# One transformer block on eight cores: single fp32 gate and up products, a residual kept in its bank, and a new split of the weights and of the work

## The chip, the cores and the metric

The kernel runs on the eight cores of one Trainium2 chip. Each core does the same program on its own eighth of the images, and nothing is exchanged between them. The time is the device time of the slowest core in microseconds (us), the median over several executions. Each core has a matrix engine (PE, with its weight loads shown as PEld), a vector engine (DVE), an activation engine (ACT), a general engine (POOL) and a queue engine (SP) that issues transfers.

## The reference

Each of 64 images of 3 x 96 x 96 is cut into 36 patches of 768 numbers. All arithmetic is fp32.

```python
h = concat(cls, patches @ W.T + b) + pos_enc            # (64, 37, 256)
xt = layernorm(layernorm(h))                            # the second one with ln_w, ln_b
prev = xt shifted by one token
K, V, R = (xt*m + prev*(1-m)) @ Wk.T / @ Wv.T / sigmoid(@ Wr.T)
S[t] = S[t-1] * sigmoid(time_decay) + K[t]
h = h + layernorm(h) + (R * (S * exp(time_first) + K) * V) @ Wo.T
u = fp4(layernorm(h))                                   # blocks of 16 along the last dim
a = silu(u @ fp4(w_gate).T) * (u @ fp4(w_up).T)         # inner width 704
out = h + fp4(a) @ fp4(w_down).T
```

`fp4` takes the largest magnitude of each block of 16, divides it by 6 for a scale, rounds to the grid 0, 0.5, 1, 1.5, 2, 3, 4, 6 and multiplies by the scale again. `h + layernorm(h)` is written as one scale and one offset per row.

## The kernel before

A core has 8 images of 37 tokens, 296 rows, in three tiles of 111, 121 and 64 rows (`COUNT`). Tile 0 is mixing group 0; tiles 1 and 2 are group 1, 185 rows wide. The gate and up weights are 1408 rows of 256 in 11 blocks of 128 rows, in four parts of 3, 3, 3 and 2 blocks (`W_PARTS`).

Nothing is scheduled at run time. Each engine has a list of calls written out by hand, runs it in order, and waits on semaphores. The order in those lists, and the list `BANK_JOBS` of which job uses which of the seven PSUM banks in which turn (an eighth bank holds small statistics), are the schedule. A job takes its bank when the job before it in that bank has freed it.

What has to be quantised to fp4 is cut into 17 units: units 0 to 3 are the gate and up parts, 4 and 5 the halves of the down weights (128 x 704), 6 to 8 the normed rows of the three tiles, 9 to 16 the hidden pieces (three for tiles 0 and 1, two for tile 2). A unit passes through nine steps:

- `block_max` (L703), `block_scale` (L710), `block_inverse` (L716), `scaled` (L722) on DVE;
- `magnitude` (L509) on ACT, with bf16 output;
- then `magic` (L730), `round_by_m` (L314) and `back_by_m` (L320), each on DVE or POOL, or in place of the three `round_fused` (L743) and `back_fused` (L749) on DVE;
- `dequant` (L326), a multiplication by the scale, on DVE or POOL.

A tile's way is: `embed` (L1041 adds the positions by a product with a selection matrix, L1047 are six products), statistics, `norm` and `residual` (ACT, L446 and L454), `turn_z` (PE transposes), `affine`, `own_part` on ACT and `mix` on DVE, `project` (L1068) for k, v and r, `scan`, `sum_and_key`, `times_value`, `times_receptance` on DVE (the last writes `rkv`, L827), `mix_out` (L1079 adds the residual `hu` by an identity product in a second bank, L1083 the product with Wo), statistics, `x_norm` (L491), the unit's quantisation, `turn_x` (L1092), gate and up products, `gate` and `hidden`, the hidden unit's quantisation, `turn_h`, `down` (L1182, L1186), `result`, store.

For tiles 0 and 1 `gate_up` (L1128) doesn't multiply fp32 by fp32. Both operands are cut into a high part that is rounded to the fp32r type and the rest, and three fp32r products are added: high by high, high by rest, rest by high. The transposed weights stand in a bank; ACT copies them three times: `weights_full` (L561, fp32, for tile 2), `weights_out` (L554, the high part), and, when PE has subtracted the high part from the bank by a product with minus the identity (`leave_rest`, L1209), `weights_rest` (L568, the rest). `x_out`, `leave_x_rest` (L1104) and `x_rest` (L527) do the same to the rows. Tile 2 has plain fp32 products in `gate_up_last` (L1144), two half-width ones beside each other.

`keep_busy` (L1027) issues products of the identity with itself, 37 in all, whose result nobody reads.

```python
for a, w in ((0, 0), (0, 1), (1, 0)):
    for k in range(KC):
        last = nc.tensor.matmul(both(ps[0:n, 0:2 * cn]), x_dqt[a][:, j, k, 0:n],
                                both(gu_t[w][:, k, :])[:, :, c0:c0 + cn], ...)
```

## Time and profile before

| | |
|---|---|
| time, median of 3 runs | 67.78 us (67.56 to 67.79) |
| span of the profiled execution, slowest core | 65.6 us (cores 65.1 to 65.6) |
| around the span: median less span | 2.2 us |
| PE busy | 59.1 us |
| DVE busy | 53.6 us |
| ACT busy | 42.4 us |
| POOL busy | 31.7 us |
| TensorE clock granted | full in all 40 slices |

The profile is of one execution, on the slowest core; its own time isn't given apart from its span, so the time around the span is taken from the median. A busy share tells how full an engine was, not what it waited for. The matrix engine's records are longer than the steps between them, since products overlap.

### The profile page before, as it was taken

The page shows a single profiled execution, that of the slowest core. Times are in us where ns is not written, and L with a number is a line of the kernel's source. Part 1 is how long each engine was busy: PE and PEld are TensorE (multiplying, and loading weights), DVE is VectorE, ACT ScalarE, POOL GpSimd, SP SyncE. Part 2 cuts the span into 40 slices and gives each one's busy share as a digit, 9 for nine tenths or more (in the row PEclk, how much of TensorE's full clock was granted, in tenths as well). Part 3 has the DMA queues.
Part 4 walks back from the last instruction along what each step waited for, and adds up shares of the span by engine and source line. Part 5 has one row for each costly group of instructions (what it writes and reads, how often), then busy time and mean ns, then how long its engine had stood idle before and what let it go on. Part 6 is the DMA issues. An engine that isn't in the chain of part 4 may idle for free. (4 is left out here: it accounts for less than half of the span.)

```text
span 65.6 us, 1195 instructions; the slowest of 8 cores (65.1 to 65.6 us)
## 1 busy us (share of the span) xinstructions
PE 59.1 (90%) x355; PEld 48.2 (73%) x355; DVE 53.6 (82%) x161; ACT 42.4 (65%) x108; POOL 31.7 (48%) x65
## 2 busy tenths in 40 slices
PE   0799999999999999969979987999999999999920
PEld 0799999878866798859956465789787266888800
DVE  0039899999989999999899997999989899997210
ACT  0761774007879969999999879974734867463100
POOL 5500000019518379817999797159697925700000
PEclk9999999999999999999999999999999999999999
DMA  0598999999951000000000000000000000000221
GB/s 0 178 189 222 298 290 298 327 316 315 347 225 46 0 0 5 0 5 0 5 0 0 0 0 0 10 0 0 0 0 0 0 0 0 0 10 5 69 76 40
DMA packets 2259, 5.38 MB, mean 82 GB/s; under 512 B 410, under 2 KB 972, under 8 KB 2124
## 3 DMA queue, kind: packets, MB, share of 16 engines
q1 hardware_dynamic: 2028, 5.25, 26.9%
q10 hardware_dynamic: 224, 0.04, 0.4%
q8 instruction: 3, 0.05, 0.3%
q14 instruction: 4, 0.03, 0.2%
HBM read 4.99 MB, written 0.30 MB: 81 GB/s over the span
## 5 line engine op out<-in xcount | busy, mean ns | idle before, releaser
L1027 PE MATMUL bank<-ident 128*128 128x128 f32 x74 | 12.2, 335 | 2.4 <-POOL cst L341 2.0
L1027 PEld LDWEIGHTS bank<-ident 128*128 128x128 f32 x74 | 11.7, 247 | 2.7 <-POOL cst L341 2.0
L326 POOL TENSOR_TENSOR gu_nat<-gu_nat,q_scale 128x768 f32<-128x768 f32 (+1 forms) x3 | 4.0, 1349 | 12.0 <-DVE gu_nat L749 11.9
L1047 PE MATMUL bank<-w_t,patch_t 128*111 128x256 f32 (+2 forms) x36 | 8.3, 379 | 0.0
L1128 PE MATMUL bank<-gu_t,x_dqt 128*111 128x512 f32 (+3 forms) x36 | 8.2, 380 | 0.0
L1068 PE MATMUL bank<-mixed,att_t 128*128 128x111 f32 (+1 forms) x48 | 7.0, 299 | 0.5 <-issue 0.5
L703 DVE TENSOR_REDUCE bank<-gu_nat 128x48 f32<-128x768 f32 (+1 forms) x4 | 3.5, 885 | 4.6 <-DMA gu_nat<-in_w_gate_up 4.6
L1128 PEld LDWEIGHTS bank<-gu_t,x_dqt 128*111 128x111 f32 (+1 forms) x36 | 6.2, 178 | 1.4
L1047 PEld LDWEIGHTS bank<-w_t,patch_t 128*111 128x111 f32 (+2 forms) x36 | 6.0, 165 | 1.8
L1068 PEld LDWEIGHTS bank<-mixed,att_t 128*128 128x128 f32 x48 | 6.6, 191 | 0.7 <-issue 0.7
L561 ACT ACTIVATE gu_full<-bank 128x384 f32<-128x384 f32 (+1 forms) x8 | 3.4, 468 | 4.1 <-PE bank L1198 4.1
L1182 PE MATMUL bank<-dn_t,h_dqt 128*111 128x256 f32 (+3 forms) x24 | 5.9, 382 | 0.0
L716 DVE RECIPROCAL bank<-q_scale 128x48 f32<-128x48 f32 (+9 forms) x17 | 5.2, 308 | 0.2
L509 ACT ACTIVATE q_abs<-gu_nat 128x768 bf16<-128x768 f32 (+1 forms) x4 | 3.1, 787 | 3.2 <-DVE gu_nat L722 3.2
L326 POOL TENSOR_TENSOR hid<-hid,q_scale 111x256 f32<-111x256 f32 (+3 forms) x6 | 3.6, 620 | 2.6 <-DVE hid L749 2.5
L1182 PEld LDWEIGHTS bank<-dn_t,h_dqt 128*111 128x111 f32 (+3 forms) x24 | 4.0, 179 | 0.9 <-ACT h_dqt L546 0.3
L546 ACT ACTIVATE h_dqt<-bank 128x222 f32<-128x222 f32 (+5 forms) x8 | 2.7, 353 | 2.9 <-PE bank L1157 2.9
L332 POOL TENSOR_TENSOR ln<-mv,cst 111x1 f32<-111x1 f32 (+2 forms) x6 | 2.1, 345 | 5.3 <-DVE mv L771 3.2
L536 ACT ACTIVATE silu<-bank 111x256 f32<-111x256 f32 (+5 forms) x8 | 2.8, 351 | 2.4 <-PE bank L1128 2.1
L475 ACT ACTIVATE mixed<-xt,vec 128x111 f32<-128x111 f32 (+1 forms) x12 | 3.9, 420 | 0.0
L789 DVE SCALAR_TENSOR_TENSOR mixed<-xt,one_minus,mixed 128x108 f32<-128x108 f32 (+1 forms) x12 | 3.7, 355 | 0.0
L722 DVE SCALAR_TENSOR_TENSOR gu_nat<-gu_nat,bank 128x768 f32<-128x768 f32 (+1 forms) x4 | 3.5, 881 | 0.1
(103 smaller groups left out, 139.5 us busy)
## 6 DMA issues: line engine op xcount, KB each, us to landing
gu_nat<-in_w_gate_up SPq DMA_DIRECT2D x3, 384.0 KB, 6.1
att_t<-in_w_mix SPq DMA_DIRECT2D x1, 1024.0 KB, 14.6
w_t<-in_w_embed SPq DMA_DIRECT2D x2, 384.0 KB, 8.8
dn_nat<-in_w_down SPq DMA_DIRECT2D x1, 704.0 KB, 12.7
patch_t<-in_patches SPq DMA_DIRECT2D x1, 363.0 KB, 10.9
patch_t<-in_patches SPq DMA_DIRECT2D x1, 333.0 KB, 7.3
gu_nat<-in_w_gate_up SPq DMA_DIRECT2D x1, 256.0 KB, 14.5
patch_t<-in_patches SPq DMA_DIRECT2D x1, 192.0 KB, 12.6
```

The source lines that it names most:

```text
L326: engine.tensor_tensor(blocks(v), blocks(v), q_scale[u][0:n, :].unsqueeze(2).broadcast_to([n, nb, BLK]), ALU.mult).then_inc(s_q[u], 1)
L475: nc.scalar.activation(mixed[:, m, k, lo:hi], xt[:, k, lo:hi], ACT.Copy, scale=vec[:, m, k:k + 1]).then_inc(s_mix, 1)
L561: nc.scalar.activation(gu_full[:, k, lo:hi], banks[bank][:, 0:hi - lo], ACT.Copy).then_inc(s_full, 1)
L703: nc.vector.tensor_reduce(q_max[u][0:n, :], blocks(value[u]), AX.X, ALU.max, apply_absolute_value=True).then_inc(s_q[u], 1)
L716: nc.vector.reciprocal(q_inv[u][0:n, :], q_scale[u][0:n, :]).then_inc(s_q[u], 1)
L722: nc.vector.scalar_tensor_tensor(v, v, -BELOW_ONE, q_inv[u][0:n, :].unsqueeze(2).broadcast_to([n, nb, BLK]), ALU.mult, ALU.mult).then_inc( ...
L789: nc.vector.scalar_tensor_tensor(own, prev, one_minus[:, m, k:k + 1], own, ALU.mult, ALU.add).then_inc(s_mixed, 1)
L1027: nc.tensor.matmul(banks[bank][:, 0:P], ident[:, :], ident[:, :], start=True, stop=True)
L1047: last = nc.tensor.matmul(ps[0:n, 0:C], patch_t[:, at:at + n], w_t[:, c, :], start=False, stop=(c == FC - 1))
L1068: last = nc.tensor.matmul(ps[:, d * w:(d + 1) * w], att_t[:, m, k, d * P:(d + 1) * P], mixed[:, m, k, lo:hi], start=(k == 0), stop=(k == K ...
L1128: last = nc.tensor.matmul(both(ps[0:n, 0:2 * cn]), x_dqt[a][:, j, k, 0:n], both(gu_t[w][:, k, :])[:, :, c0:c0 + cn], start=(a == w == k == ...
L1182: last = nc.tensor.matmul(ps[0:n, 0:C], h_dqt[0:rows, j, at, t0:t0 + n], dn_t[0:rows, c, :], start=begin, stop=end)
```

## The change

- **Single products.** `gate_up` multiplies fp32 by fp32 (`x_full` by `gu_full`), once instead of three times. `weights_out`, `weights_rest`, `leave_rest`, `x_rest`, `leave_x_rest` and the negative identity go. `weights_full` frees the bank.
- **Residual.** ACT writes the residual into the bank of the embedding instead of into `hu`, and `mix_out` adds the product with Wo there. The identity products go; `em` banks stay taken until `keep_residual`.
- **Third tile.** Its products up to `mix_out` are 66 rows wide instead of 64 (`ROWS`), two of them padding. Its normed rows are folded: 128 partitions x 128 instead of 64 x 256, so the unit's steps are half as long, and one transpose does for two.
- **Parts** of 2, 3, 3 and 3 blocks instead of 3, 3, 3 and 2.
- **Positions** are loaded as 80 rows instead of 74 and multiplied in before the patches land (`place`), for all three tiles.
- **Engines.** `block_scale` of units 0, 4, 8, 12, 15 and 16 goes to POOL, and which engine does which step of a unit changes for many units.
- **Fillers** are 21 instead of 37, none after the first embedding.
- **Loads** in the order gate-up 0, 1, 2, positions, embedding weights a, patches 0, embedding weights b, patches 1, gate-up 3, patches 2, mixing, down (before: gate-up 0, 1, patches 0, embedding a, positions, embedding b, gate-up 2, patches 1, down, patches 2, mixing, gate-up 3).
- All lists and `BANK_JOBS` are new. Some semaphores that counted over tiles are one for each tile now.

```diff
-W_PARTS = [(0, 3), (3, 6), (6, 9), (9, NU)]
+W_PARTS = [(0, 2), (2, 5), (5, 8), (8, NU)]
+ROWS = COUNT[:LAST] + [HALF + 2]
+SCALED_BY_POOL = (0, 4, 8, 12, 15, 16)
 def residual(j):
-    nc.scalar.activation(hu[0:n, j, :], banks[bank][0:n, 0:C], ACT.Identity,
-                         scale=ln1[0:n, j, 5:6], bias=ln1[0:n, j, 3:4]).then_inc(free[bank], 1)
+    nc.scalar.activation(banks[bank][0:n, 0:C], banks[bank][0:n, 0:C], ACT.Identity,
+                         scale=ln1[0:n, j, 5:6], bias=ln1[0:n, j, 3:4]).then_inc(s_hu[j], 1)
 def mix_out(j):
-    nc.tensor.matmul(ps[0:n, 0:C], ident[0:n, 0:n], hu[0:n, j, :], start=True, stop=False)
     for k in range(KC):
-        last = nc.tensor.matmul(ps[0:n, 0:C], rkv[g][:, k, at:at + n], att_t[:, 3, k, :],
-                                start=False, stop=(k == KC - 1))
+        last = nc.tensor.matmul(banks[bank][0:n, 0:C], rkv_flat[g][:, k * w + at:k * w + at + n],
+                                att_t[:, 3, k, :], start=False, stop=(k == KC - 1), skip_group_check=True)
 def gate_up(j, p):
-    for a, w in ((0, 0), (0, 1), (1, 0)):
-        for k in range(KC):
-            last = nc.tensor.matmul(both(ps[0:n, 0:2 * cn]), x_dqt[a][:, j, k, 0:n],
-                                    both(gu_t[w][:, k, :])[:, :, c0:c0 + cn], ...)
+    for k in range(KC):
+        last = nc.tensor.matmul(both(ps[0:n, 0:2 * cn]), x_full[:, j, k, 0:n],
+                                both(gu_full[:, k, :])[:, :, c0:c0 + cn],
+                                start=(k == 0), stop=(k == KC - 1))
 # POOL's list after constants() and selection()
-dequant(1) ln1(0) ln1(1) ln1(2) back(2) dequant(2) ln3(0) back(3) round(4) dequant(3) back(4)
-ln3(1) dequant(4) ln3(2) dequant(7) back(5) dequant(5) round(10) dequant(8) back(10) round(9)
-dequant(10) back(9) dequant(9) dequant(11) dequant(12) dequant(14) dequant(13)
+scale(0) round(0) back(0) dequant(1) dequant(0) ln1(0) back(2) ln1(1) ln1(2) dequant(2) round(3)
+ln3(0) scale(4) back(3) dequant(3) round(6) back(6) dequant(6) ln3(1) back(4) ln3(2) scale(8)
+dequant(4) dequant(5) round(8) back(8) dequant(8) round(9) scale(12) back(9) round(10) back(10)
+dequant(9) dequant(10) round(13) dequant(12) scale(16) scale(15) dequant(13) dequant(15)
+round(16) back(16)
 # PE's list up to the products of tile 1
-fillers(29) embed(0) turn_weights(0) embed(1) leave_rest(0,0) turn_z(0) embed(2) leave_rest(0,1)
-fillers(2) project(0,k) turn_z(1) project(0,v) project(0,r) turn_z(2) turn_weights(1) mix_out(0)
-turn_weights(2) project(1,r) project(1,k) project(1,v) leave_rest(1,0) fillers(1) leave_rest x3
-mix_out(1) mix_out(2) turn_weights(3) turn_x(0) fillers(2) leave_rest x2 leave_x_rest(0)
-gate_up(0,*) turn_x(1) fillers(3) leave_x_rest(1) gate_up(1,*)
+fillers(16) place(0) place(1) place(2) fillers(5) embed(0) embed(1) turn_weights(0) turn_z(0)
+embed(2) project(0,k) project(0,r) project(0,v) turn_z(1) turn_z(2) turn_weights(1) mix_out(0)
+project(1,k) project(1,v) project(1,r) turn_weights(2) mix_out(1) mix_out(2) turn_x(0)
+turn_weights(3) gate_up(0,*) turn_x(1) gate_up(1,*)
```

## Rows read from the trace of the kernel before

**Rows 1.** The page, its head and part 1: engine, busy us, share, instructions.

```profile
span 65.6 us, 1195 instructions; the slowest of 8 cores (65.1 to 65.6 us)
PE 59.1 (90%) x355; PEld 48.2 (73%) x355; DVE 53.6 (82%) x161; ACT 42.4 (65%) x108; POOL 31.7 (48%) x65
```

**Rows 2.** Windows: stretch and length, then PE, PEld, DVE, ACT, POOL busy.

```profile
26.62:40.63 14.01, 12.38 (x70) 9.57 (x69) 12.86 (x41) 13.30 (x34) 10.93 (x14) 1.00 0.00 1
42.25:60.20 17.95, 17.95 (x106) 13.65 (x105) 16.80 (x66) 10.75 (x33) 10.43 (x14) 1.00 0.00 1
```

**Rows 3.** The chain that ended last: start, us, what.

```profile
40.65 4.03 PE bank L1128 x18
...
45.84 3.96 PE bank L1128 x18
...
61.25 1.49 PE bank L1186 x24
```

**Rows 4.** Groups by line and form, PE: busy us, mean ns of one.

```profile
L1128 PE MATMUL bank<-gu_t,x_dqt 128*121 128x512 f32 x12 | 3.0, 403 | 0.0
...
L1209 PE MATMUL bank<-gu_t,minus 128*128 128x384 f32 x6 | 2.2, 422 | 0.0
...
L1144 PE MATMUL bank<-gu_full,x_full 128*64 128x512 f32 x8 | 1.9, 605 | 0.0
...
L1128 PE MATMUL bank<-gu_t,x_dqt 128*121 128x384 f32 x6 | 1.2, 341 | 0.0
...
L1079 PE MATMUL bank<-hu,ident 121*121 121x256 f32 x2 | 0.6, 380 | 0.0
```

**Rows 5.** Timeline of SP, two issues of loads: start, us, instruction.

```profile
1.68 0.43 SPq L273 DMA_DIRECT2D patch_t<-in_patches  x1
...
3.00 0.34 SPq L277 DMA_DIRECT2D w_t<-in_w_embed  x1
```

**Rows 6.** The page, parts 2 and 6: transfers by slice; issue to landing, tile 0's patches.

```profile
DMA  0598999999951000000000000000000000000221
...
patch_t<-in_patches SPq DMA_DIRECT2D x1, 333.0 KB, 7.3
```

**Rows 7.** Tile w_t: its two loads, issue to landing.

```profile
DMA to landing us min/median/max: 8.2/8.8/9.4
```

**Rows 8.** Timeline of PE: first embedding, first projection, first turn of normed rows.

```profile
12.06 2.76 PE L1047 MATMUL bank<-w_t,patch_t 128*111 128x256 f32 x12
...
22.69 1.04 PE L1068 MATMUL bank<-mixed,att_t 128*128 128x111 f32 x8
...
38.67 0.41 PE L1092 MATMUL bank<-ident,u 111*128 111x111 f32 x2 [0.29 <-DVE u L326]
```

**Rows 9.** Groups by line and form, ACT.

```profile
L554 ACT ACTIVATE gu_t<-bank 128x384 fp32r<-128x384 f32 x6 | 2.8, 520 | 0.0
...
L568 ACT ACTIVATE gu_t<-bank 128x384 fp32r<-128x384 f32 x6 | 2.7, 481 | 0.0
```

**Rows 10.** Groups by line and form, DVE.

```profile
L743 DVE SCALAR_TENSOR_TENSOR gu_nat<-q_abs,gu_nat 128x768 f32<-128x768 bf16 x2 | 1.9, 948 | 0.0
...
L730 DVE TENSOR_SCALAR q_abs<-q_abs 128x704 bf16<-128x704 bf16 x2 | 0.7, 334 | 0.0
```

**Rows 11.** Timeline of DVE: an addition, and the mixed rows of groups 0 and 1.

```profile
19.26 0.96 DVE L314 TENSOR_TENSOR gu_nat<-gu_nat,q_abs 128x768 f32<-128x768 f32 x1
...
26.21 0.39 DVE L827 SCALAR_TENSOR_TENSOR rkv<-r_sb,bank 128x222 f32<-128x222 f32 x1
...
34.49 0.54 DVE L827 SCALAR_TENSOR_TENSOR rkv<-r_sb,bank 128x370 f32<-128x370 f32 x1
```

**Rows 12.** Timeline of POOL.

```profile
19.41 0.86 POOL L332 TENSOR_TENSOR ln<-mv,cst 121x1 f32<-121x1 f32 x1 [2.06 <-DVE mv L771]
...
24.43 1.65 POOL L320 TENSOR_TENSOR gu_nat<-q_abs,gu_nat 128x768 f32<-128x768 bf16 x1
```

**Rows 13.** Groups by line and form, POOL.

```profile
L326 POOL TENSOR_TENSOR u<-u,q_scale 64x256 f32<-64x256 f32 x1 | 0.6, 615 | 0.0
```

More of the change, by code:

```diff
@@ L182, in build @@
         group = lambda name: [sb(f"{name}{g}", [P, KC, WIDTH[g]]) for g in range(len(GROUPS))]
-        r_sb, s_sb, sk_sb, rkv = (group(n) for n in ("r_sb", "s_sb", "sk_sb", "rkv"))
+        r_sb, s_sb, sk_sb = (group(n) for n in ("r_sb", "s_sb", "sk_sb"))
+        rkv_flat = [sb(f"rkv{g}", [P, KC * WIDTH[g] + ROWS[LAST] - HALF]) for g in range(len(GROUPS))]
         h2 = sb("h2", [P, TILES, C])
@@ L190, in build @@
         u2 = sb("u2", [P, TILES, C])
-        x_dqt = [sb(f"x_dqt{part}", [P, LAST, KC, X_WIDTH], F32R) for part in range(2)]
-        x_full = sb("x_full", [P, KC, HALF])
+        x_full = sb("x_full", [P, TILES, KC, P])
         silu = sb("silu", [P, TILES, INNER])
@@ L597, in _ @@
             magnitude(1)
+            magnitude(2)
+            norm(0)
+            residual(0)
+            affine(0)
             weights_full(0, 0)
[L599 to L611 removed]
@@ L905, in _ @@
-            block_inverse(3)
-            times_receptance(0)
-            scaled(4)
-            scaled(3)
+            magic(2)
+            embed_stats(0)
+            others()
+            embed_mean(0)
+            embed_variances(0)
+            block_max(3)
+            block_scale(3)
+            round_by_m(2)
+            embed_stats(1)
+            block_inverse(3)
+            embed_mean(1)
+            scaled(3)
+            embed_variances(1)
+            mix(0, 0)
+            mix(0, 2)
@@ L909, in _ @@
+            embed_stats(2)
+            embed_mean(2)
+            embed_variances(2)
+            mix(0, 1)
+            magic(3)
+            scan(0)
+            sum_and_key(0)
+            times_value(0)
+            block_max(5)
+            times_receptance(0)
+            block_max(4)
+            mix(1, 0)
             mixing_stats(0)
-            mix(1, 2)
             mixing_mean(0)
-            mix(1, 0)
             mixing_variance(0)
             mix(1, 1)
-            magic(3)
-            round_by_m(3)
@@ L941, in _ @@
             scaled(7)
-            magic(5)
-            round_by_m(5)
+            round_fused(5)
             round_fused(7)
             back_fused(7)
+            dequant(7)
+            back_fused(5)
             block_max(8)
+            hidden(0, 1)
+            block_inverse(8)
             hidden(0, 0)
-            block_scale(8)
-            hidden(0, 1)
+            scaled(8)
+            block_max(10)
+            hidden(0, 2)
+            magic(8)
             block_max(9)
-            block_inverse(8)
@@ L952, in _ @@
-            block_max(10)
+            block_max(11)
+            block_scale(9)
+            block_scale(11)
             block_scale(10)
-            scaled(8)
+            block_inverse(9)
+            block_inverse(11)
+            scaled(9)
             block_inverse(10)
-            hidden(0, 2)
+            hidden(1, 0)
+            magic(9)
+            scaled(11)
             scaled(10)
-            block_scale(9)
-            block_max(11)
-            round_fused(8)
-            magic(10)
@@ L962, in _ @@
-            back_fused(8)
-            block_inverse(9)
-            hidden(1, 0)
-            block_scale(11)
-            scaled(9)
             block_max(12)
             hidden(1, 1)
-            block_scale(12)
-            magic(9)
+            round_fused(11)
+            magic(10)
+            back_fused(11)
+            hidden(1, 2)
+            block_inverse(12)
             block_max(13)
-            block_inverse(11)
-            hidden(1, 2)
+            scaled(12)
+            dequant(11)
@@ L1001, in _ @@
             round_fused(15)
+            dequant(14)
             back_fused(15)
-            scaled(16)
-            dequant(15)
-            round_fused(16)
-            back_fused(16)
+            result(0)
+            magic(16)
             dequant(16)
-            result(0)
             result(1)
@@ L1090, in turn_x @@
                 ps, done = take("xt", j)
+                if j == LAST:
+                    nc.tensor.transpose(ps[:, 0:P], u2[:, j, 0:P], ident[:, :]).then_inc(done, 1)
+                    return
                 for k in range(KC):
@@ L1137, in gate_up_last @@
                 pe.wait_ge(free[bank], used + 1)
-                pe.wait_ge(s_full, KC * len(W_PARTS))
+                for part in range(len(W_PARTS)):
+                    for k in range(KC):
+                        bank, used = bank_of("wt", part, k)
+                        pe.wait_ge(free[bank], used + 1)
                 ps, done = take("gu", j, p)
```

511 lines of the change are left out of this document (212 added, 299 removed), and 14 rows, old and new, of the table BANK_JOBS.

## The prediction, made before the changed kernel had run

> **What bounds the kernel now.** I read the page first. Its engines' shares [rows 1] show PE nearly full and DVE close behind, and no engine with room to spare but POOL. PE's share is inflated: it holds 37 filler products and records that overlap. So I read the windows next [rows 2], to see who is full in which stage. In the middle stage (26.6 to 40.6 us) ACT has 13.3 of 14.0 us, DVE 12.9, POOL 10.9, and PE only 12.4 with fillers in it: ACT sets the pace there, copying the weights three times, and DVE with it. In the last stage (42 to 60 us) PE has no gap at all and DVE 16.8 of 17.95: they are tied. Then the chain of waits [rows 3]: it runs through PE from the first gate and up product at 40.65 almost without a break to the last down product, which ends at 62.74. The time of the end is therefore the time at which the gate and up products begin, plus what PE does after it, as long as DVE keeps up. The timelines of PE, DVE, ACT and POOL give the stations that I follow below.
>
> **What the edits cost each engine.**
>
> PE, added: a gate and up product of 512 columns. The nearest row is tile 2's fp32 product of 512 columns: eight records in 1.9 us, two halves side by side, so four steps of some 0.47 us [rows 4]. A fp32 product is two such records. Per tile that is 8 records of 512 columns and 4 of 384 (three quarters of it): 8 x 0.45 + 4 x 0.34 = 5.0 us against 4.03 and 3.96 now [rows 3]; for the fp32r products one record of 512 columns costs 3.0/12 = 0.25 us and one of 384 1.2/6 = 0.20 [rows 4]. Both tiles: +1.9 us. The lower bound is +1.6 (0.43 a record), the upper one takes the row's mean of 605 ns for each record, nothing overlapping: 8 x 0.605 + 4 x 0.45 = 6.6 a tile, +5.3 in all. I take 1.9, since the 605 ns belong to records that overlap two deep and their steps are what counts.
>
> PE, removed: the eight products with minus the identity, 2.2 us for the six wide ones [rows 4] and some 0.5 for the narrow; four of the rows' kind, some 0.6; three identity products of the residual, 0.6 each [rows 4] or about 0.45 as steps: 1.4; two selection products that now lie ahead of the patches, 0.9; eight fillers behind the first embedding, 0.25 each: 2.0. Together 7.6 off, 1.9 on: PE has 5.7 us less to do after 12 us. It can't give all of it back, because the fillers and part of the rest filled waits.
>
> ACT, removed: six copies L554 and six L568, 2.8 and 2.7 us [rows 9], their four narrow ones, two of the rows and the negative identity, about 2.4 more: 8 us. In the middle stage about 6 of them. The third tile's norm is cut in two instructions, +0.3. Writing the residual to a bank instead of memory has no row; between 0.1 less and 0.2 more for each of three. I take 0; both ends move the sum by less than 0.6.
>
> DVE: a step of 768 columns is 0.948 us [rows 10], some 0.32 for 256 columns. Unit 0 loses three of them and gets one `magic` (0.33 or less [rows 10]): -2.5. Unit 3 loses its rounding, -0.65. Unit 6 loses three of 256 columns and gets a short one, -0.85. Unit 8 loses two and has the rest at half length, -1.0. Units 13, 15 and 16 together -0.8, six block scales -0.9. Unit 4 gets a rounding, +0.9, unit 5 two fused steps for two, one of them short, +0.55; units 7, 11 and 14 a `dequant`, +0.8. Sum -4.5 us, of which 2.5 before 17 us, about 0.3 in the middle and 1.8 in the last stage.
>
> POOL: a step of 768 columns is 1.65 us [rows 12], one of 256 columns 0.62 [rows 13]. It gets unit 0 (3.2), unit 3's rounding and wider part (2.5), unit 6 (2.0), unit 8 at 128 columns (0.5 net), steps of 13, 15 and 16 (1.9), six scales (between nothing and 0.86 each [rows 12]; I take 0.25, 1.5 in all), and loses 4.8. Sum +6.8: 31.7 becomes some 38.5. POOL becomes an engine on the path.
>
> **A rule against it.** The one addition on DVE that lies beside a step of POOL, at 19.26 beside 19.41, takes 0.96 us [rows 11, 12], against 0.948 for the same length with POOL idle [rows 10]: no contention is seen. The Trainium skill (GPSIMD Engine Reference, Specifications) says that POOL shares its memory interfaces with VectorE, with contention when a VectorE instruction has two SBUF inputs, as these have. By the row the 6.8 us moved cost DVE nothing; by the rule they would lengthen its steps, which is the contention rival below.
>
> **The loads.** The embedding begins at 12.06 [rows 8] behind 29 fillers, when tile 0's patches had landed (1.68 + 7.3 = 9.0 us [rows 5, 6]) and its second weights were about to (3.0 + 9.4 = 12.4 [rows 5, 7]). In the new order the two have 1821 and 2205 KB ahead of and in them instead of 1101 and 1943. At the pace between those two landings, 842 KB in 3.4 us, the patches land at 11.9 and the weights at 13.4, just ahead of the half of the embedding that wants them. PE reaches that point at 12.0 (16 fillers, three selection products, 5 fillers). So the first embedding starts as before; if the pace is less by a tenth it starts 1 us later. The Trainium skill (DMA: Bandwidth & Descriptors, Why a DMA increments its semaphore by 16 and not by 1) says that a load is spread over the largest number of DMA engines, 16 at most, that divides its rows: 2 for 74 rows, 16 for 80. By that rule the second weights would land up to 1 us earlier than my 13.4, which would change nothing as the first half takes until then. The down weights come last, at 21.6 us like all transfers now [rows 6]; their first use is at 24, so nothing waits.
>
> **Station by station.**
> 1. First projection: 22.69 [rows 8]. Off the way from 12.06: two selection products 0.9, two L1209 0.65, two fillers 0.45, two transposes fewer 0.2; but the transpose of z then waits 0.4 for statistics and norm. It starts at 20.9 to 21.1: 1.6 ahead.
> 2. Group 0's mixed rows: 26.21 [rows 11]. DVE has mixing, scan and two products in a row with one `block_max` of 0.9 between: 25.3, 0.9 ahead. PE waits some 0.7 for it.
> 3. Group 1: `own_part` no longer sits behind copies of the weights; its first projection starts 1.9 ahead, and the rows at 34.49 [rows 11] come at 32.4, 2.1 ahead. `mix_out(1)` and `(2)` are shorter by 0.9 of identity products: 3.0 ahead.
> 4. `turn_x(0)` at 38.67 [rows 8]: DVE's `magic(6)` ends at 33.2, POOL rounds, takes back and scales, 0.75 + 0.67 + 0.62, to 35.2: 3.4 ahead. POOL has `back(3)` and `dequant(3)` in front of that, to 32.8, so 0.4 in hand. ACT copies parts 2 and 3, then x: gate and up from 36.7 instead of 40.65, 3.9 ahead. One product more per step takes 1.0 back: tile 0 ends at 41.7 instead of 44.68, 3.0 ahead.
> 5. Tile 1's rows are late next: DVE has units 4, 5 and 7 in a row, and `turn_x(1)` comes at 41.5, its copy at 42.4. Gate and up of tile 1 run 42.4 to 47.4, against 49.80 (45.84 + 3.96): 2.4 ahead.
> 6. The tail: PE's list from there has the same products less one transpose, 12.8 us against 12.94. DVE from `back_fused(5)` on has 1.8 us less than in the window from 42.25 [rows 2] and ends at 58.0. PE ends at 60.1 against 62.74.
>
> That is -2.6 us. Such a walk counts every handover at its shortest; six handovers at 0.05 give back 0.3: -2.3. Against the profiled execution: 65.6 - 2.3 = 63.3 span, plus the 2.2 around it: **65.5 us**, from a median of 67.78 (span 65.6 [rows 1]).
>
> **The rivals.**
> - *As above, 0.50:* 65.5, its own range 64.7 to 66.3.
> - *POOL or DVE late in the middle, gain halved, 0.20:* for it speaks that POOL has 0.4 us in hand before unit 6, and that DVE does units 4, 5 and 7 ahead of `turn_x(1)`. Each 1 us of lateness at `turn_x(1)` is 1 us at the end: 66.7 (66.3 to 67.4).
> - *PE's waits of stations 2 and 5 go too, 0.12:* 1.3 us more: 64.2.
> - *POOL becomes the bound, slower, 0.08:* its steps for unit 6 come behind the wide unit 3. The walk has 2.3 us of gain and 0.7 between tile 0's products and tile 1's, so it is slower from the point where tile 0's products begin later than 39.7, 3.0 us behind the walk. Unit 3's steps on POOL (1.65 + 1.65 + 1.5) fully exposed are 4.8 us; less the 0.4 in hand 4.4 late, 1.4 slower: 69.2. Against it: `magic(3)` should be done by 23, long before.
> - *Contention of POOL and DVE, 0.04:* a DVE step with two memory inputs takes twice its time under the 6.8 us moved. About half of DVE's steps are such: 3.4 us on an engine that bounds, against 2.3 gained: 68.9. The Trainium skill (GPSIMD Engine Reference, Specifications) speaks for it. The addition of 0.96 us speaks against it.
> - *Single products cost their full 605 ns, 0.03:* +3.4 us on PE in its own stage: 68.9.
> - *The change does nothing, since DVE was the bound all along, 0.03:* 67.8. DVE's 4.5 us less speak against it.
>
> **How the numbers follow.** Within 0.5% (0.34 us) this kernel's measurement can't tell a change. Faster by more: 0.50 + 0.20 + 0.12 = 0.82. Same: 0.05, the last case and the edge of the halved one. Slower: 0.13. The range 64.3 to 67.5 leaves out the slower cases and about half of the 64.2 one, together near 0.2.
>
> **What the profile after would show.** L1128 as 24 records of about 0.45 us a step and 5.0 us a tile; the first embedding at 12.0 to 12.3; `rkv` of group 1 at 32.4; gate and up from 36.7 and, for tile 1, from 42.4; ACT down to some 35 us busy, DVE 49, POOL 38 to 39; no gap of PE over 0.3 us after 47. Wrong would make it: POOL holding `dequant(6)` beyond 36, loads pushing the embedding to 13, or a tail in which PE waits for `dequant` of the hidden units, where DVE and PE are tied to within 0.5 us.

## The result, and the profile of the changed kernel

The changed kernel takes 65.04 us, the median of five executions, against 67.75 us. Four of the five lie between 64.88 and 65.09; the fifth took 69.84 with a mean granted clock of 0.86 on two cores, a slow state that a kernel can fall into and that this ratio and those below leave out. The ratio is 0.9627, with a 95% interval of 0.9595 to 0.9658. The profiled execution took 64.96 us for a span of 63.1. Forecast were 65.5 us and a span of 63.3.

The page of the changed kernel, head and part 1 (answers to [rows 1]):

```profile
span 63.1 us, 1047 instructions; the slowest of 8 cores (61.9 to 63.1 us)
...
PE 54.3 (86%) x292; PEld 38.6 (61%) x292; DVE 50.3 (80%) x151; ACT 36.7 (58%) x90; POOL 39.5 (63%) x79
```

The granted clock is full in all 40 slices. ACT has 5.7 us less than before, DVE 3.3 less, POOL 7.8 more. Next the same two windows as [rows 2], of the changed kernel:

```profile
26.62:40.63 14.01, 12.69 (x60) 8.24 (x59) 13.65 (x43) 11.01 (x25) 10.81 (x16) 1.00 0.00 1
42.25:60.20 17.95, 17.84 (x104) 11.08 (x103) 15.14 (x57) 9.31 (x28) 12.20 (x20) 1.00 0.04 12
```

The first window is now DVE's (13.65 of 14.01), with ACT 2.3 us lighter. In the second PE still has almost no gap (17.84 of 17.95), and DVE is 1.7 us lighter.

The timeline of PE with the stations of the walk (start, us, instruction, idle time and what ended it). It answers to [rows 3, 8]; line 1023 is the embedding, 1009 `place`, 1044 `project`, 1069 `turn_x`, 1088 `gate_up`, 1149 the last down products:

```profile
8.84 1.52 PE L1009 MATMUL bank<-pos,select 74*111 74x256 f32 x6 [0.91 <-DMA pos<-in_positions]
...
11.76 5.68 PE L1023 MATMUL bank<-w_t,patch_t 128*111 128x256 f32 x24 [0.29 <-DMA patch_t<-in_patches]
...
20.97 3.01 PE L1044 MATMUL bank<-mixed,att_t 128*128 128x111 f32 x24
...
35.12 0.41 PE L1069 MATMUL bank<-ident,u 111*128 111x111 f32 x2 [0.39 <-POOL u L329]
...
36.26 5.12 PE L1088 MATMUL bank<-gu_full,x_full 128*111 128x512 f32 x12
...
42.05 4.99 PE L1088 MATMUL bank<-gu_full,x_full 128*121 128x512 f32 x12 [0.46 <-ACT x_full L550]
...
58.62 1.53 PE L1149 MATMUL bank<-dn_t,h_dqt 128*64 128x128 f32 x24
```

Gate and up begin 4.4 us earlier than before (36.26 against 40.65), each tile's products take 1.0 to 1.1 us more, and PE ends at 60.19 (the chain's last row is 58.70 with 1.49 us) instead of 62.74. That is 2.55 us ahead, and the span is 2.5 us shorter.

The rows of DVE that answer to [rows 11], the mixed rows of the two groups (start, us, instruction):

```profile
25.43 0.38 DVE L807 SCALAR_TENSOR_TENSOR rkv<-r_sb,bank 128x222 f32<-128x222 f32 x1
...
32.09 0.54 DVE L807 SCALAR_TENSOR_TENSOR rkv<-r_sb,bank 128x370 f32<-128x370 f32 x1
```

### The profile page after: what moved, and what is told of

It reads as the page before. It is cut to its first block, busy times and chain, and to the rows that moved or that the text cites. A ratio compares the mean times of both kernels' runs of the same rounds, so it can differ in the third digit from the quotient of the medians.

```text
span 63.1 us, 1047 instructions; the slowest of 8 cores (61.9 to 63.1 us)
## 1 busy us (share of the span) xinstructions
PE 54.3 (86%) x292; PEld 38.6 (61%) x292; DVE 50.3 (80%) x151; ACT 36.7 (58%) x90; POOL 39.5 (63%) x79
## 4 chain that ended last, share of the span: by engine, by line
DVE 44%; PE 16%; ACT 10%; DMA 9%; POOL 8%; issue 7%; SPq 1%; DVEq 0%; ACTq 0%
DMA gu_nat<-in_w_gate_up 9%; DVE bank L686 5%; PE bank L1023 4%; DVE bank L696 4%; ACT q_abs L541 3%; DVE gu_nat L702 3%; PE bank L1044 3%; DVE q_abs L710 3%; DVE mixed L769 3%; DVE hid L702 3%; PE bank L1145 3%; DVE hid L832 3%; PE bank L1149 2%; DVE q_scale L336 2%; ACT xt L490 2%
## 5 line engine op out<-in xcount | busy, mean ns | idle before, releaser
L1088 PE MATMUL bank<-gu_full,x_full 128*111 128x512 f32 (+3 forms) x24 | 10.1, 563 | 0.5 <-ACT x_full L550 0.5
L997 PE MATMUL bank<-ident 128*128 128x128 f32 x42 | 7.2, 348 | 2.0 <-POOL cst L351 2.0
L997 PEld LDWEIGHTS bank<-ident 128*128 128x128 f32 x42 | 7.0, 261 | 2.1 <-POOL cst L351 2.0
L1088 PEld LDWEIGHTS bank<-gu_full,x_full 128*111 128x111 f32 (+1 forms) x24 | 4.1, 180 | 5.6 <-issue 4.3
L317 POOL TENSOR_TENSOR gu_nat<-gu_nat,q_abs 128x512 f32<-128x512 f32 (+1 forms) x2 | 2.8, 1400 | 3.3 <-DVE q_abs L710 3.3
L541 ACT ACTIVATE q_abs<-hid 111x256 bf16<-111x256 f32 (+5 forms) x8 | 3.1, 387 | 2.8 <-DVE hid L702 2.7
L323 POOL TENSOR_TENSOR gu_nat<-q_abs,gu_nat 128x768 f32<-128x768 bf16 (+1 forms) x3 | 4.5, 1491 | 0.2
L1161 PE MATMUL bank<-ident,gu_nat 128*128 128x128 f32 x22 | 3.5, 280 | 1.2 <-ACT r_sb L509 0.7
L329 POOL TENSOR_TENSOR hid<-hid,q_scale 111x256 f32<-111x256 f32 (+2 forms) x5 | 3.2, 641 | 1.9 <-DVE hid L729 1.8
L710 DVE TENSOR_SCALAR q_abs<-q_abs 111x256 bf16<-111x256 bf16 (+6 forms) x10 | 3.2, 323 | 1.1 <-ACT q_abs L541 0.9
## 6 DMA issues: line engine op xcount, KB each, us to landing
att_t<-in_w_mix SPq DMA_DIRECT2D x1, 1024.0 KB, 13.3
patch_t<-in_patches SPq DMA_DIRECT2D x1, 192.0 KB, 10.5
```

Of the source, the lines that this page charges most:

```text
L323: engine.tensor_tensor(v, q_abs[u][0:n, :], v, ALU.subtract).then_inc(s_q[u], 1)
L329: engine.tensor_tensor(blocks(v), blocks(v), q_scale[u][0:n, :].unsqueeze(2).broadcast_to([n, nb, BLK]), ALU.mult).then_inc(s_q[u], 1)
L541: nc.scalar.activation(q_abs[u][0:n, :], value[u], ACT.Abs, scale=MAGIC).then_inc(s_q[u], 1)
L710: nc.vector.tensor_scalar(q_abs[u][0:n, :], q_abs[u][0:n, :], 1.5 * MAGIC, None, ALU.max).then_inc(s_q[u], 1)
L997: nc.tensor.matmul(banks[bank][:, 0:P], ident[:, :], ident[:, :], start=True, stop=True)
L1088: last = nc.tensor.matmul(both(ps[0:n, 0:2 * cn]), x_full[:, j, k, 0:n], both(gu_full[:, k, :])[:, :, c0:c0 + cn], start=(k == 0), stop=(k ...
```

## The experiments

All ratios are to the kernel before, run on the same chip. "Undo" means the changed kernel with one part taken back; what it costs is the difference of its ratio to 0.9627, times 67.75 us.

**1. Single products alone.** The kernel before with `gate_up` as single fp32 products; the copies `weights_out`, `weights_rest`, `x_rest`, the negative identity and the `leave_*` products are gone. All else is as before.

```diff
-for a, w in ((0, 0), (0, 1), (1, 0)):
-    for k in range(KC):
-        last = nc.tensor.matmul(..., x_dqt[a][...], both(gu_t[w][:, k, :])[...], ...)
+for k in range(KC):
+    last = nc.tensor.matmul(..., x_full[:, j, k, 0:n], both(gu_full[:, k, :])[...], ...)
-weights_out(part, k); leave_rest(part, k); weights_rest(part, k); leave_x_rest(j); x_rest(j)
```

> The kernel before with single fp32 gate and up products alone: the high and rest copies, the products with minus the identity and the three-product sum are out, every list is otherwise as before, fillers and all. If the gain of the whole change is the relief of ACT (14 weight copies and 2 row copies fewer, some 7 us), the gate and up products start 1.5 us or more earlier than 40.65 and the time falls to 66.5 to 67.2 in spite of 1.9 us more products. If DVE's list held the middle stage, they start only 0.5 to 1 us earlier (turn_x(0) at 38.2 or later), and the longer products eat that: 67.6 to 68.6, no gain or a loss.

Measured: 67.91 us, ratio 1.0044 (1.0013 to 1.0074). The timeline of PE of this kernel, and then a window of 12.9 us (columns as in [rows 2]) of the kernel before and of this one:

```profile
38.59 0.41 PE L1067 MATMUL bank<-ident,u 111*128 111x111 f32 x2 [0.29 <-DVE u L326]
...
39.52 4.98 PE L1099 MATMUL bank<-gu_full,x_full 128*111 128x512 f32 x12
```

```profile
26.62:39.52 12.90, 11.65 (x68) 9.10 (x66) 12.15 (x37) 12.19 (x32) 10.11 (x12) 1.00 0.00 1
```

```profile
26.62:39.52 12.90, 11.27 (x61) 8.09 (x59) 12.20 (x38) 9.32 (x24) 10.41 (x12) 1.00 0.00 1
```

ACT's busy time in that window falls from 12.2 to 9.3 us; DVE's stays (12.15, 12.20). Yet `turn_x(0)` comes at 38.59, against 38.67 in [rows 8], and it still waits for DVE. Gate and up start 1.1 us earlier (39.52 against 40.65), by the products and copies that are gone between `turn_x(0)` and there. Both tiles' products then take 1.9 us more, of which the missing product between the tiles gives back some 0.4. So ACT did not set the pace of this stretch. DVE's list did.

**2. The same without the fillers behind the first embedding.**

```diff
-keep_busy(2, "r", 0)
-keep_busy(1, "wo", 1)
-keep_busy(2, "gu", 0, 1)
-keep_busy(3, "gu", 1, 1)
```

> The same, and the eight fillers behind the first embedding are left out too. If they only filled waits, it equals the run with fillers within 0.3 us, the granted clock full. If PE was on the path where they stand, it is 0.3 to 1.0 us faster. If the clock needs them, some slices show a lower clock and it is slower.

Measured: 67.96 us, ratio 1.0023 (0.999 to 1.0056), no different from experiment 1. The granted clock is full in all 40 slices of the slowest core, 0.992 to 1.0 as the mean of the others. So the clock does not need the late fillers, and no gain by leaving them out is shown. In the profiled executions the first projection starts 0.4 us earlier without them (22.22 against 22.60) and then waits for DVE; of the 2.0 us that the prediction took off PE for them, no more than that lay on the path.

**3. Undo the residual in its bank.** ACT writes `hu` in memory, and an identity product puts it back into the bank.

```diff
-nc.scalar.activation(banks[bank][0:n, 0:C], banks[bank][0:n, 0:C], ACT.Identity, ...)
+nc.scalar.activation(hu[0:n, j, :], banks[bank][0:n, 0:C], ACT.Identity, ...)
+nc.tensor.matmul(banks[bank][0:n, 0:C], ident[0:n, 0:n], hu[0:n, j, :], start=True, stop=True)
```

> The changed kernel, but the residual goes to memory and into the bank by an identity product again, in the same bank, ahead of the product with Wo. My walk has PE waiting 0.4 to 0.7 us ahead of mix_out(0) and none ahead of mix_out(1) and (2), while turn_x(0) waits for POOL at 35.1: so 0.9 us more PE work is hidden there and the time rises by 0.0 to 0.3 us (65.0 to 65.4). Rival: PE is on the path from mix_out(1) on, then +0.9 us, 65.9.

Measured: 65.40 us, ratio 0.9666 (0.9627 to 0.9704): 0.26 us more than the changed kernel by the ratios, whose intervals overlap. Three identity products, each 0.45 us as a step, hide for the most part. How much shows isn't settled: in its profiled execution gate and up start 0.63 us later (36.89 against 36.26), of which 0.2 was there before the first identity product (`turn_z(0)` at 18.26 against 18.07).

**4. Contention by itself.** A program that computes no part of the model. DVE does four kinds of step on 512 columns: alone, beside a row of POOL additions, and beside a row of POOL's one-column steps.

```diff
+nc.vector.tensor_tensor(v[i], in_a, in_b, ALU.add)                              # two fp32 inputs in memory
+nc.vector.scalar_tensor_tensor(v[i], in_h, 1.5, in_a, ALU.max, ALU.add)         # bf16 and fp32 in memory
+nc.vector.scalar_tensor_tensor(v[i], in_a, 1.5, bank, ALU.mult, ALU.mult)       # one in memory, one in a bank
+nc.vector.tensor_scalar(h[i], in_h, 1.5, None, ALU.max)                         # one bf16 input
+nc.gpsimd.tensor_tensor(p[i], pin_a, pin_b, ALU.add)                            # POOL, twelve beside them
```

> No part of the model: DVE's four kinds of step of 512 columns (two fp32 inputs in memory; one bf16 and one fp32 input in memory; one input in memory and one in a bank; one bf16 input in memory), three of each, first with POOL idle, then beside POOL's two-input additions of 512 columns back to back, then beside POOL's one-column steps. The output is not the model's. If the two engines exclude each other for steps with two inputs in memory, DVE's first two kinds take up to a whole POOL step more (0.69 becomes 1.3 or more) and POOL's one-column steps (0.19 alone) last as long as the DVE step beside them (0.6 to 0.9), while the kind with an input in a bank stays as alone. If there is no contention, as I held in the prediction, all take the same in all three.

Groups by line and form of this program (busy us, mean ns of one):

```profile
L208 POOL TENSOR_TENSOR p_beside<-pin_a,pin_b 128x512 f32<-128x512 f32 x12 | 17.6, 1499 | 0.1
L211 POOL TENSOR_TENSOR one_beside<-small_in 128x1 f32<-128x1 f32 x40 | 8.8, 263 | 0.1
L176 DVE SCALAR_TENSOR_TENSOR v_beside<-in_h,in_a 128x512 f32<-128x512 bf16 x3 | 5.1, 1744 | 0.0
L208 POOL TENSOR_TENSOR p_alone<-pin_a,pin_b 128x512 f32<-128x512 f32 x4 | 4.9, 1260 | 7.6 <-DVE h_alone L182 7.6
L173 DVE TENSOR_TENSOR v_beside<-in_a,in_b 128x512 f32<-128x512 f32 x3 | 4.0, 1397 | 5.7 <-POOL one_alone L211 5.7
L182 DVE TENSOR_SCALAR h_beside<-in_h 128x512 bf16<-128x512 bf16 x3 | 3.3, 1159 | 0.0
...
L173 DVE TENSOR_TENSOR v_alone<-in_a,in_b 128x512 f32<-128x512 f32 x3 | 1.9, 685 | 0.0
...
L179 DVE SCALAR_TENSOR_TENSOR v_alone<-in_a,bank 128x512 f32<-128x512 f32 x3 | 1.9, 677 | 0.0
L179 DVE SCALAR_TENSOR_TENSOR v_beside<-in_a,bank 128x512 f32<-128x512 f32 x3 | 1.9, 674 | 0.0
...
L182 DVE TENSOR_SCALAR h_alone<-in_h 128x512 bf16<-128x512 bf16 x3 | 0.7, 282 | 0.0
L211 POOL TENSOR_TENSOR one_alone<-small_in 128x1 f32<-128x1 f32 x4 | 0.6, 193 | 0.0
```

A DVE step with two inputs in memory takes twice its time and more beside POOL's additions (685 to 1397 ns, 681 to 1744), a bf16 step with one input four times (282 to 1159), and one that has an input in a bank nothing more (677, 674). POOL's additions pay too, 1260 to 1499 ns in the mean of all twelve. POOL's one-column steps are held up the other way round: the six that lie wholly beside DVE's steps with two inputs in memory take 644 to 699 ns, as long as the DVE step beside them (684 to 688), and those beside the steps with an input in a bank 186 to 190, as alone. The contention that the prediction denied exists.

**5. Undo the 80 rows of positions.**

```diff
-POS_ROWS = 80
+POS_ROWS = 74
```

> The changed kernel with the positions loaded as 74 rows, as before. If a load runs on the largest number of DMA engines up to 16 that divides its rows (2 for 74, 16 for 80), the positions and the loads queued behind them on those two engines land later: positions 1 to 2 us later than 8.8, second embedding weights 0.5 to 1 us later than 11.7, and the first embedding ends 0.4 to 1 us later; the end moves by 0.2 to 0.8 us (65.2 to 65.8). Rival: the number of rows doesn't matter, all within 0.1 us.

Measured: six executions from 66.55 to 68.67 us, median 68.25. The ratio, 0.9885 (0.9845 to 0.9924), is taken from two of them, 66.55 and 66.81 us, in which one core has a mean granted clock of 0.974 and the others of 0.994 or more. It is 1.7 us more than the changed kernel, where 0.2 to 0.8 were expected. In the other four, 68.20 to 68.67 us, one or two cores have 0.949; what those cost beyond the 1.7 is not explained here. The timeline of PE, the clock row and two of the cores, of the execution with 66.81:

```profile
10.25 1.52 PE L1009 MATMUL bank<-pos,select 74*111 74x256 f32 x6 [3.08 <-DMA pos<-in_positions]
11.61 2.29 PE L997 MATMUL bank<-ident 128*128 128x128 f32 x10
13.69 6.04 PE L1023 MATMUL bank<-w_t,patch_t 128*111 128x256 f32 x24
```

```profile
PEclk9999999558999999999999999999999999999999
```

```profile
core 0: 64.9 us, clock 0.974
...
core 5: 62.3 us, clock 1.000
```

The positions are there 1.4 us later (10.25 against 8.84); over the eight cores the selection products start at 9.3 to 10.6 instead of 8.2 to 8.8. PE has been idle for 3.08 us by then, and on core 0 the granted clock falls to about half, the lower of its two levels (1.2 and 2.4 GHz), for two slices: the same five fillers (ten records) take 2.29 us instead of 1.28. The other cores kept the clock and end up to 2.6 us before core 0, core 7 too, where PE was idle for 2.81 us at the same place. The Trainium skill (DMA: Bandwidth & Descriptors, Why a DMA increments its semaphore by 16 and not by 1) says that a load goes over the largest number of engines, 16 at most, that divides its rows, so 2 for 74 rows; the direction of the measurement agrees.

**6. Undo the move of unit 6 to POOL.** DVE does the normed rows of tile 0 in fused steps.

```diff
 # POOL's list
-round(6) back(6) dequant(6)
 # DVE's list
-magic(6) inverse(4) scaled(4)
+round_fused(6) inverse(4) back_fused(6) dequant(6) scaled(4)
```

> The changed kernel with unit 6 rounded, taken back and scaled on DVE as before (two fused steps and the multiplication) instead of on POOL. If POOL's three steps (2.0 us) are what turn_x(0) waits for, turn_x(0) comes 0.7 us earlier than 35.12, but DVE's later units (4, 5, 7) come 1.0 us later, so turn_x(1) comes at 42 and the time is 0.3 to 0.8 us longer (65.3 to 65.8). Rival: DVE has slack there, then it is faster by up to 0.5.

Measured: 66.14 us, ratio 0.9799 (0.9773 to 0.9824), 1.2 us more than the changed kernel, where 0.3 to 0.8 were expected. The timeline of PE:

```profile
34.60 0.35 PE L1068 MATMUL bank<-ident,u 111*128 111x111 f32 x2
...
36.70 0.55 PE L1160 MATMUL bank<-ident,gu_nat 128*128 128x128 f32 x3 [1.42 <-ACT gu_full L572]
37.08 5.11 PE L1087 MATMUL bank<-gu_full,x_full 128*111 128x512 f32 x12
```

`turn_x(0)` is 0.5 us earlier, as DVE is quicker at a step than POOL. But tile 0's gate and up start 0.8 later, since PE then waits 1.42 us for ACT's copy of the weights, and tile 1's at 42.87 instead of 42.05. The copy is late because of DVE: with unit 6 on it, DVE comes to `scaled(4)` at 34.18 instead of 33.25, ACT's `magnitude(4)` waits for that (35.10 instead of 34.28), and the copies stand behind it in ACT's list. POOL as the engine of unit 6 is right although it is the slower one, as it leaves DVE's list free.

**7. Undo the parts.**

```diff
-W_PARTS = [(0, 2), (2, 5), (5, 8), (8, NU)]
+W_PARTS = [(0, 3), (3, 6), (6, 9), (9, NU)]
```

> The changed kernel with weight parts of 3, 3, 3 and 2 blocks instead of 2, 3, 3 and 3, everything else as it is. The first part's steps get 0.35 us longer each and lie in the start chain (DVE's first maximum to magic(2) ahead of the first statistics), and the first part lands 0.5 us later. If that chain sets the first norm, as the chain of waits of the changed kernel says, the first norm comes 0.5 to 1.2 us later and the time rises by 0.3 to 1.0 (65.3 to 66.0). If the first embedding sets it, nothing changes, or the shorter last part gains 0.2.

Measured: 68.85 us, ratio 1.0191 (1.016 to 1.0222). This one part, taken back, costs 3.8 us, more than the whole change gains; 0.3 to 1.0 were expected. The timelines of DVE, POOL, ACT and PE, and the clock row, of this kernel:

```profile
11.28 1.92 DVE L723 SCALAR_TENSOR_TENSOR gu_nat<-q_abs,gu_nat 128x768 f32<-128x768 bf16 x1
...
16.47 0.97 DVE L710 TENSOR_SCALAR q_abs<-q_abs 128x768 bf16<-128x768 bf16 x1 [0.91 <-ACT q_abs L541]
```

```profile
10.74 1.65 POOL L323 TENSOR_TENSOR gu_nat<-q_abs,gu_nat 128x768 f32<-128x768 bf16 x1
14.28 2.95 POOL L329 TENSOR_TENSOR gu_nat<-gu_nat,q_scale 128x768 f32<-128x768 f32 x2 [1.89 <-DVE gu_nat L729]
...
19.23 0.86 POOL L342 TENSOR_TENSOR ln<-ln 111x2 f32<-111x2 f32 x1
```

```profile
20.12 0.56 ACT L472 ACTIVATE z<-bank,ln 111x256 f32<-111x256 f32 x1 [3.69 <-POOL ln L342]
```

```profile
20.74 0.41 PE L1032 MATMUL bank<-ident,z 111*128 111x111 f32 x2 [2.58 <-ACT z L472]
20.98 4.44 PE L1023 MATMUL bank<-w_t,patch_t 128*66 128x256 f32 x12
```

```profile
PEclk9999999999999559999999999999999999999997
```

A first part of 768 columns makes POOL's two steps 1.65 us each instead of 1.15, and they now reach into DVE's `round_fused(1)`: 1.92 us where it takes 0.96 with POOL idle. DVE is 1.6 us late at `magic(2)` (16.47 against 14.90), which takes 0.97 beside POOL's scaling. The first tile's statistics stand behind it, and its norm on ACT starts 2.67 us later than in the changed kernel (20.12 against 17.45). 0.6 us of that is the larger first part itself (DVE's step at 11.28 started at 10.68 in the changed kernel). The other 2.1 are three steps that are longer beside a step of the other engine: `round_fused(1)` by 0.96, `magic(2)` by 0.43 (0.54 in the changed kernel) and POOL's small step at 19.23, beside an addition of DVE, by 0.67 (0.19 there). So most of the delay is contention.

PE waits 2.58 us for the norm, and behind that wait the cores 0 and 7 have the lower clock: the third tile's embedding takes 4.44 us against 2.75. The wait alone does not decide it, as all eight cores wait for 2.41 to 2.59 us here and six keep the clock. In the other executions between one and seven cores have a mean clock of 0.975 or less.

**8. Undo the two padding rows of the third tile.**

```diff
-ROWS = COUNT[:LAST] + [HALF + 2]
+ROWS = list(COUNT)
```

> The changed kernel with the third tile 64 rows wide instead of 66 up to mix_out (padding unused). In the trace of before the 64-wide products take the same time, except some 0.05 to 0.1 us where a 64-wide run follows a wider one. If that is all, +0.0 to +0.2 us (65.0 to 65.2), below what can be told. Rival: narrow products wait for the array at each change of width, and it is 0.5 us or more slower.

Measured: 65.29 us, ratio 0.9664 (0.9627 to 0.9701). The interval overlaps that of the changed kernel; a worth of the 66 rows is not shown.

**9. The first tile's statistics ahead of `magic(2)` on DVE.**

```diff
-magic(2) embed_stats(0) others() embed_mean(0) embed_variances(0)
+others() embed_stats(0) embed_mean(0) embed_variances(0) magic(2)
```

> The changed kernel with one change in DVE's list: the first embedding's statistics, mean and variances, with the small step of the mixing factors ahead of them, come before magic(2) instead of behind it. In the changed kernel's trace DVE stands idle 0.91 us for ACT's magnitude(2) while the embedding is ready at 14.7, and has almost no other gap until 56. If DVE's list is the bound of the changed kernel, filling this gap gives 0.2 to 0.5 us (64.5 to 64.9). Rival: PE or ACT set the middle, then 0.0.

Measured: 64.92 us (64.40 to 65.74), ratio 0.9584 (0.9527 to 0.9641). The statistics start at 14.84 instead of 15.36, and `magic(2)` takes 0.36 us instead of 0.54, no longer beside POOL's `dequant`. But in the profiled execution cores 2 and 3 have a mean granted clock of 0.982. The shortest execution of all, 64.40 us, is here, but the interval overlaps that of the changed kernel, so that it is faster is not shown.

**10. Undo the fold of the third tile's normed rows.** 64 partitions x 256 again.

```diff
-return u2[:, j, 0:P], P, XB // KC
+return u2[0:COUNT[j], j, :], COUNT[j], XB
```

> The changed kernel with the third tile's normed rows as 64 x 256 again instead of folded to 128 x 128: unit 8's steps twice as long on DVE (0.4 us more in all) and POOL (0.6 us more), one ACT instruction instead of two (0.3 us less), two transposes. If DVE is the bound: +0.3 to +0.7 us (65.3 to 65.8). If POOL's unit 8 sits on the way to turn_x(2), up to +1.

Measured: 65.54 us, ratio 0.9712 (0.9666 to 0.9758), 0.57 us more by the ratios. The timelines of POOL and of PE show where:

```profile
45.23 0.67 POOL L315 TENSOR_TENSOR u<-u,q_abs 64x256 f32<-64x256 f32 x1
...
46.72 0.61 POOL L327 TENSOR_TENSOR u<-u,q_scale 64x256 f32<-64x256 f32 x1
```

```profile
47.38 0.34 PE L1058 MATMUL bank<-ident,u 64*128 64x64 f32 x2 [0.35 <-POOL u L327]
```

The three steps take 0.67, 0.67 and 0.61 us. In the changed kernel they take 0.43, 0.43 and 0.40 us and the turn comes at 46.87, straight behind tile 1's products. PE has no slack in this stage, so the 0.5 us goes to the end.

**11. 74 rows again, and eight fillers more.** It tells the late landing from the clock.

```diff
-POS_ROWS = 80
+POS_ROWS = 74
-keep_busy(8, "em", 2)
+keep_busy(16, "em", 2)
 place(0)
```

> The changed kernel with positions of 74 rows, and eight fillers more ahead of them, so that PE is busy until they land. With 74 rows PE stood idle 3.1 us on core 0 and the granted clock of that core fell to half for two slices; the other cores kept theirs and were 0.3 us longer than with 80. If the fall of the clock is what costs 1.5 of the 1.8 us, this gives it back: 65.2 to 65.6. If the late landing costs it, it stays near 66.7.

Measured: 65.49 us, ratio 0.9697 (0.9663 to 0.9731). The embedding starts at 12.76 (11.76 in the changed kernel, 13.69 in experiment 5), and no core's mean clock is under 0.992 in the profiled execution (0.981 is the lowest of the other five). Of the 1.7 us of experiment 5, the fillers give back 1.3 (ratio 0.9885 to 0.9697); 0.45 remain. The late landing explains them, but the fillers themselves hold PE to 10.5, so the two are not told apart.

**12. Parts of 3, 3, 3 and 2, and eight fillers ahead of `turn_z(0)`.**

```diff
-W_PARTS = [(0, 2), (2, 5), (5, 8), (8, NU)]
+W_PARTS = [(0, 3), (3, 6), (6, 9), (9, NU)]
 turn_weights(0)
+keep_busy(8, "zt", 0)
 turn_z(0)
```

> The changed kernel with parts of 3, 3, 3 and 2 blocks, and eight fillers where PE stood idle 2.6 us ahead of the first turn of normed rows. The clock of two cores fell there, and those two ended 1.6 us behind the others (67.0 and 66.6 against 64.8 to 65.4). With fillers all cores should keep the clock: 67.2 to 67.6. What then stays above 65.04, some 2.4 us, is the later first norm (20.1 against 17.45), of which POOL's and DVE's longer steps for unit 0 and DVE's doubled fused step beside POOL are the parts. Rival: the clock has nothing to do with it, 68.9 as without fillers.

Measured: 67.38 us, ratio 0.9988 (0.9959 to 1.0016). The timeline of PE of this kernel:

```profile
17.96 1.95 PE L997 MATMUL bank<-ident 128*128 128x128 f32 x16
20.70 0.41 PE L1032 MATMUL bank<-ident,z 111*128 111x111 f32 x2 [0.80 <-ACT z L472]
20.95 2.75 PE L1023 MATMUL bank<-w_t,patch_t 128*66 128x256 f32 x12
```

All eight cores have the full clock in this profile, 0.992 or more in every execution, and the third embedding is back at 2.75 us. DVE's step beside POOL is as long as in experiment 7 (1.93 us). So of the 3.8 us of experiment 7 about 1.4 was the clock (ratio 1.0191 to 0.9988) and 2.4 (0.9988 to 0.9627) is the first tile's norm, most of it contention: its turn comes at 20.70 against 18.07, 2.6 us later, and the end is 2.4 later.

## Why the prediction came out, and where it failed

The time lay within its range, and PE's stations, with PE's end 2.6 us ahead, are those of the trace (2.55). Two reasons given on the way were wrong, and that they did no harm was in part luck. Point by point:

- **Products: right.** 24 records, the 16 of 512 columns 600 to 604 ns each in the mean, that overlap, 5.12 and 4.99 us a tile against a forecast of 5.0. The rival that each costs its whole record is out.
- **The walk: right to 0.5 us at every station.** First embedding 11.76 (12.0 to 12.3 forecast), first projection 20.97 (20.9 to 21.1), group 0's mixed rows 25.43 (25.3), group 1's 32.09 (32.4), `turn_x(0)` 35.12 (35.2) behind POOL's `dequant(6)`, gate and up 36.26 (36.7), tile 1's 42.05 (42.4), end 60.19 (60.1). The loads came as forecast: tile 0's patches at 11.8 (11.9), the second weights at 13.2 (13.4). But POOL had 0.1 us in hand before unit 6 and not 0.4 (its `dequant(3)` ends at 32.79, DVE's `magic(6)` at 32.87), so the halved gain, given 0.20, was nearer than it looked.
- **The tail: 0.35 us too short.** 13.15 us lie between the end of tile 1's products (42.05 + 4.99 = 47.04) and PE's end, 12.8 were forecast; that tile 1 ended 0.36 earlier than the forecast 47.4 cancelled it, by luck.
- **The allowance of 0.3 us for handovers: not needed.** The walk's span without it is 63.0, the measured one 63.1. The rest of the 0.46 us between 65.5 and 65.04 lies around the span: 1.9 us in the profiled execution against the 2.2 taken.
- **Busy sums: sized a little low.** ACT 36.7 (forecast 35), DVE 50.3 (49), POOL 39.5 (38 to 39). A block scale on POOL took 0.31 us in the mean, not 0.25. Without the copies ACT's busy time is 6.0 us less (42.4 to 36.4, experiments 1 and 2), not 8, and in the window of experiment 1 2.9, where about 6 were forecast for the middle stage.
- **The residual in a bank: right that it is cheap.** It takes 0.51 to 0.54 us; into memory it took 0.55 to 0.57. But the identity products that it saves, 1.4 us of PE, were worth 0.26 at the end (experiment 3).

**The step that failed: "no contention is seen", and so, by the row, "the 6.8 us moved cost DVE nothing".** The evidence was misread. [Rows 11, 12] show DVE's addition undisturbed at 0.96 us, but in the same rows POOL's one-column step beside it takes 0.86 us, where POOL does the same step in 0.19 at other times. That row *was* the contention, with POOL as the one that waited. The changed kernel shows it both ways; timelines of DVE and then of POOL:

```profile
14.90 0.54 DVE L710 TENSOR_SCALAR q_abs<-q_abs 128x768 bf16<-128x768 bf16 x1 [0.91 <-ACT q_abs L541]
...
17.37 0.95 DVE L317 TENSOR_TENSOR gu_nat<-gu_nat,q_abs 128x768 f32<-128x768 f32 x1
...
47.60 0.82 DVE L729 SCALAR_TENSOR_TENSOR hid<-q_abs,hid 111x192 f32<-111x192 bf16 x1
```

```profile
17.22 0.19 POOL L342 TENSOR_TENSOR ln<-ln 111x2 f32<-111x2 f32 x1
17.37 0.99 POOL L342 TENSOR_TENSOR ln<-ln,cst 111x1 f32<-111x1 f32 x1
...
47.48 0.72 POOL L323 TENSOR_TENSOR hid<-q_abs,hid 111x256 f32<-111x256 bf16 x1
```

DVE's step at 47.60 takes 0.82 us instead of 0.35, POOL's at 17.37 takes 0.99 instead of 0.19, and ACT's residual of tile 0 waits 0.38 us behind the latter. Over the changed kernel I count some 1.2 us of such lengthening on DVE (0.47 and 0.20 for two steps of 192 columns, 0.19 and 0.24 for two `magic`, 0.08 for one `back`), about as much as DVE's busy sum is above its forecast, and most of it in the stage where DVE has room. That is why the prediction's time held although its reason did not: of POOL's work little happens to lie across DVE's two-input steps in the order chosen. For the prediction this was luck. Experiment 7 shows what it costs when it does: 2.1 us on the way to the first norm, against 2.7 gained by the whole change.

The Trainium skill (GPSIMD Engine Reference, Specifications) says that POOL shares its interfaces to the memory (SBUF) with VectorE, with contention against VectorE instructions that have two SBUF inputs or run in a 2-port perf mode. Experiment 4 agrees on the two inputs, and the step with an input in a bank, unchanged at 674 ns, agrees as well. That the bf16 step with one input (282 to 1159 ns) is of the other kind, no run here shows.

**The reading that failed: "ACT sets the pace there", "and DVE with it", in the middle stage.** It was read from busy sums, 13.3 of 14.0 us against DVE's 12.9 [rows 2]. Experiment 1 took 2.9 us off ACT there and moved `turn_x(0)` by less than 0.1. In the old lists the relief of ACT was therefore no gain of its own. The rival with 0.03, DVE as the bound all along, had this stage right; its time was wrong, since the change makes DVE's list shorter. The walk escaped the error since it followed DVE's list, where the moves to POOL count; taking one of them back costs 1.2 us (experiment 6).

**What the prediction did not size.** It let the new parts and the 80 rows count for nothing of their own (the second weights landing earlier by the rule on rows "would change nothing"). It looked at the second weights, which land at about the same time with 74 rows (13.1, experiment 5), and not at the positions, which PE now needs before the patches and waits for. Taken back one at a time, these two cost the most:

| part taken back | cost, us | of it the clock |
|---|---|---|
| parts 2, 3, 3, 3 (experiments 7, 12) | 3.8 | 1.4 |
| positions as 80 rows (5, 11) | 1.7 | 1.3 |
| unit 6 on POOL (6) | 1.2 | |
| third tile's fold (10) | 0.6 | |
| residual in its bank (3) | 0.26, intervals overlap | |
| 66 rows (8) | 0.25, intervals overlap | |

They add up to more than the 2.7 us gained. The likely reason, which no run tests, is that the new lists were made for all of them together; that the order of POOL and DVE fits a first part of 512 columns better than one of 768, experiment 7 shows. And the single products, which name the change, are worth nothing alone (ratio 1.0044).

What stays open: how much of the gain is owed to each of the moves of units 0, 3, 8, 13, 15 and 16, to the new order of the loads and to the positions multiplied in ahead of the patches, none of which was taken back by itself. Nor was the three-product form tried in the new lists, so what the single products are worth there is not known: in experiment 6 PE waits 1.42 us for ACT's copy of the weights, and with three products ACT would have three times as many copies.

## What to carry to other kernels

A busy sum near the length of a window doesn't name the engine that sets its pace; follow the list of the engine that the critical product waits for, and test by taking work off the other. When work goes to POOL beside a vector engine with two inputs in memory, look at both engines' rows in a suspected overlap, since either may be the one that waits, and give DVE steps with an input in a bank meanwhile. Where fillers are taken out at the start of a kernel, a late transfer or norm there can cost twice, by its own delay and by the clock, as in experiments 5 and 7.
